# Weights split into halves once per call instead of once per head, and the loop over pairs of heads unrolled

### What is the reference?

```python
xp = jnp.transpose(x, (0, 2, 3, 1))                # x here: group-normalized, (4, 512, 64, 32)
xn = _layernorm(xp, gamma1, beta1)
qkv = xn @ w_qkv + b_qkv                           # w_qkv 512 x 1536
q, k, v = jnp.split(qkv, 3, axis=-1)
q, k, v = (to_heads(q), to_heads(k), to_heads(v))  # (b, 8, 2048, 64)
scores = jnp.einsum('bhqd,bhkd->bhqk', q, k) * scale
attn = jax.nn.softmax(scores, axis=-1)
o = jnp.einsum('bhqk,bhkd->bhqd', attn, v)
o = _layernorm(o, gamma2, beta2)
o = o @ w_out + b_out                              # w_out 512 x 512
o = o + xn
...
x = x + _L0_conv_ref(_gn(x), ...)
```

### Which lines change?

All of `w_qkv` and `w_out` is loaded into SBUF once, ahead of the first batch, split there into halves by ScalarE and GpSimd, and the halves are written to a DRAM scratch. Heads load both halves straight from the scratch into `w_halves`; `w_out`'s halves come from it too. The splits in the slots are gone. The loop over pairs is Python's, so that all four pairs are straight code on all engines; the loop over batches stays. The tiles `w_all`, `w_all_h` (32 KB a partition each) share their space with `xh`, `xl` and others that are written later.

```diff
+        with ExitStack() as shared:
+            w_all = shared.enter_context(nc.sbuf_tensor("w_all", [P, NK, 4 * C], F32))
+            w_all_h = shared.enter_context(nc.sbuf_tensor("w_all_h", [P, NK, 4 * C], F32R))
...
             def load_qk_weights(b_h, h):
                 sp.wait_ge(qk_lo, h * NT)
-                sp.wait_ge(wq_lo, h)
                 for i in range(2):
                     col = b_h * DH + i * C
-                    sp.dma_start(wq_raw[:, :, i * DH:(i + 1) * DH], w_v[:, :, bass.ds(col, DH)]).then_inc(wq_in, 16)
+                    for half in range(2):
+                        sp.dma_start(w_halves[:, half, :, i * DH:(i + 1) * DH].bitcast(F32),
+                                     w_dram[half, :, :, col:col + DH]).then_inc(wq_in, 16)
...
             def beside_last(b, slot, u):
-                if u == LOAD_WO:
-                    sp.wait_ge(turn_full, slot.h * NT + NT)
-                    sp.dma_start(wo_raw, wo_v).then_inc(wo_in, 16)
                 if u == LOAD_OB:
                     sp.wait_ge(pv_done, slot.units)
+                    sp.dma_start(wo_h.bitcast(F32), wo_dram[0]).then_inc(wo_in, 16)
+                    sp.dma_start(wo_l.bitcast(F32), wo_dram[1]).then_inc(wo_in, 16)
...
             load_x(0, 0)
+            for k in range(NK):
+                sp.dma_start(w_all[:, k, 0:3 * C], w_v[:, k, :]).then_inc(w_in[k], 16)
+                sp.dma_start(w_all[:, k, 3 * C:4 * C], wo_v[:, k, :]).then_inc(w_in[k], 16)
+            for k in range(NK):
+                sp.wait_ge(w_lo, k + 1)
+                for half, tile in enumerate((w_all_h[:, k, :].bitcast(F32), w_all[:, k, :])):
+                    sp.dma_start(w_dram[half, :, k, :], tile[:, 0:3 * C]).then_inc(w_out, 16)
+                    sp.dma_start(wo_dram[half, :, k, :], tile[:, 3 * C:4 * C]).then_inc(w_out, 16)
+            sp.wait_ge(w_out, 64 * NK)
...
             def batch(b, final=False):
+                sp.wait_ge(po_ready, b * (NT * NK))
                 load_qk_weights(0, b * HEADS)
...
-                with sp.Fori(0, HEADS // 2 - 1) as p:
+                for p in range(HEADS // 2 - 1):
...
         def _(pool):
...
-                if u == SPLIT_QK and slot.has_pair:
-                    split_qk(slot.h + 2)
-                if u == SPLIT_V and slot.has_pair and not slot.odd:
-                    split_v(slot.pair + 1)
...
+            for k in range(NK):
+                pool.wait_ge(w_hi, k + 1)
+                nc.gpsimd.tensor_tensor(w_all[:, k, :], w_all[:, k, :], w_all_h[:, k, :], ALU.subtract).then_inc(w_lo, 1)
             for t in range(3):
                 sum_squares(0, 0, t)
...
         def _(act):
...
             act.wait_ge(par_in, 80)
+            for k in range(NK):
+                act.wait_ge(w_in[k], 32)
+                nc.scalar.activation(w_all_h[:, k, :], w_all[:, k, :], ACT.Copy).then_inc(w_hi, 1)
             norm_first(0, 0)
+            act.wait_ge(w_out, 64 * NK)
...
         def _(dve):
...
             def beside_last(b, u):
-                if u in SPLIT_WO:
-                    k = SPLIT_WO[u]
-                    dve.wait_ge(wo_hi, b * NK + k + 1)
-                    nc.vector.tensor_tensor(wo_l[:, k, :], wo_raw[:, k, :], wo_h[:, k, :], ALU.subtract).then_inc(wo_lo, 1)
```

More of the change, by code:

```diff
@@ L58 @@
           {24 + 2 * t: t for t in range(NT)}]
-LOAD_WEIGHTS, SPLIT_QK, SPLIT_V = 16, 21, 23
+LOAD_QK, LOAD_V = 16, 16
 NM_TURN = {UPB * n + AHEAD: n + 1 for n in range(NT)}
 FOLD = {UPB * n + LAG: n - 1 for n in range(NT)}
-LOAD_WO, LOAD_OB, LOAD_Z = 1, 5, 14
-SPLIT_WO = {8 + k: k for k in range(NK)}
+LOAD_OB, LOAD_Z = 5, 14
 OUT_STATS = {UPB * t + LAG + 10 + i: (t, i) for t in range(NT - 1) for i in range(2)}
@@ L137, in program @@
     z_dram = nc.dram_tensor("z_scratch", (BATCH, P, NK, T), F32, kind="Internal").ap()
+    w_dram = nc.dram_tensor("w_scratch", (2, P, NK, 3 * C), F32, kind="Internal").ap()
+    wo_dram = nc.dram_tensor("wo_scratch", (2, P, NK, C), F32, kind="Internal").ap()
     o_dram = nc.dram_tensor("o_scratch", (BATCH, T, C), F32, kind="Internal").ap()
@@ L171, in program @@
         acc = sb("acc", [P, 2, W])
-        wq_raw = sb("wq_raw", [P, NK, P])
         w_halves = sb("w_halves", [P, 4, NK, P], F32R)
-        wv_raw = sb("wv_raw", [P, NK, P])
         wq_h, wq_l, wv_h, wv_l = (w_halves[:, i, :, :] for i in range(4))
@@ L207, in program @@
         qk_h, qk_l = rs[:, 0, :].bitcast(F32R), rs[:, 1, :].bitcast(F32R)
-        wo_raw = vt[:, :].rearrange("p (k w) -> p k w", w=W)
         wo_h = v_hl[:, 0, :, :].rearrange("p t c -> p (t c)").rearrange("p (k w) -> p k w", w=W)
@@ L227, in program @@
         z_ready, z_out, rows_set = sem("z_ready"), sem("z_out"), sem("rows_set")
-        wq_in, wq_hi, wq_lo = sem("wq_in"), sem("wq_hi"), sem("wq_lo")
-        wv_in, wv_hi, wv_lo = sem("wv_in"), sem("wv_hi"), sem("wv_lo")
+        w_in, w_hi, w_lo, w_out = [sem(f"w_in{k}") for k in range(NK)], sem("w_hi"), sem("w_lo"), sem("w_out")
+        wq_in, wv_in = sem("wq_in"), sem("wv_in")
         qk_full, qk_hi, qk_lo, dup_in = sem("qk_full"), sem("qk_hi"), sem("qk_lo"), sem("dup_in")
@@ L245, in program @@
         ob_in = [sem(f"ob_in{t}") for t in range(NT)]
-        wo_in, wo_hi, wo_lo = sem("wo_in"), sem("wo_hi"), sem("wo_lo")
+        wo_in = sem("wo_in")
         bn2_done, mv2_done, ve2_ready, std2_ready, inv2_ready = (sem("bn2_done"), sem("mv2_done"), sem("ve2_ready"),
@@ L266, in load_qk_weights @@
                 sp.wait_ge(qk_lo, h * NT)
-                sp.wait_ge(wq_lo, h)
                 for i in range(2):
                     col = b_h * DH + i * C
-                    sp.dma_start(wq_raw[:, :, i * DH:(i + 1) * DH], w_v[:, :, bass.ds(col, DH)]).then_inc(wq_in, 16)
+                    for half in range(2):
+                        sp.dma_start(w_halves[:, half, :, i * DH:(i + 1) * DH].bitcast(F32),
+                                     w_dram[half, :, :, col:col + DH]).then_inc(wq_in, 16)
                     sp.dma_start(b_qk[i * DH:(i + 1) * DH, :],
-                                 b_qkv[bass.ds(col, DH)].rearrange("(p o) -> p o", o=1)).then_inc(wq_in, 16)
+                                 b_qkv[col:col + DH].rearrange("(p o) -> p o", o=1)).then_inc(wq_in, 16)
             def load_v_weights(b_p, pair):
                 sp.wait_ge(vt_ready, pair * NT)
-                sp.wait_ge(wv_lo, pair)
                 col = b_p * P + 2 * C
-                sp.dma_start(wv_raw[:, :, :], w_v[:, :, bass.ds(col, P)]).then_inc(wv_in, 16)
-                sp.dma_start(b_v[:, :], b_qkv[bass.ds(col, P)].rearrange("(p o) -> p o", o=1)).then_inc(wv_in, 16)
+                for half in range(2):
+                    sp.dma_start(w_halves[:, 2 + half, :, :].bitcast(F32), w_dram[half, :, :, col:col + P]).then_inc(wv_in, 16)
+                sp.dma_start(b_v[:, :], b_qkv[col:col + P].rearrange("(p o) -> p o", o=1)).then_inc(wv_in, 16)
             def duplicate(h, s, t):
@@ L325, in beside_last @@
                 if u == LOAD_Z:
-                    sp.wait_ge(wo_lo, b * NK + NK)
+                    sp.wait_ge(turn_full, slot.h * NT + NT)
                     sp.wait_ge(z_out, b * (16 * NT) + 16 * NT)
@@ L348, in beside @@
                     store_heads(b, b_h + (-1 if q < 0 else 0), slot.h + (-1 if q < 0 else 0), q % NT)
-                if u == LOAD_WEIGHTS and slot.has_pair:
+                if u == LOAD_QK and slot.has_pair:
                     load_qk_weights(b_h + 2, slot.h + 2)
-                    if not slot.odd:
-                        load_v_weights(p + 1, slot.pair + 1)
+                if u == LOAD_V and not slot.odd and slot.has_pair:
+                    load_v_weights(p + 1, slot.pair + 1)
                 t = ended(QK_PROJ, u)
@@ L458, in batch @@
                 sum_squares(b, 0, 3)
[L459 to L462, removed]
+                for t in range(1, NT):
                     add_x(b, t)
@@ L473, in batch @@
                     nc.gpsimd.tensor_tensor(q_lm[s][DH:P, :], zeros, zeros, ALU.add).then_inc(rows_set, 1)
-                split_qk(b * HEADS + 1)
                 for slot, u in opening(b):
                     unit(slot, u)
-                with pool.Fori(0, HEADS // 2 - 1) as p:
+                for p in range(HEADS // 2 - 1):
                     for slot, u in turn(b, p):
@@ L493, in _ @@
         def _(act):
[L494 to L502, removed]
             def qk_halves(h, s, t, free, bank=BANK_PROJ):
@@ L550, in unit @@
                     v_halves(slot.h + 1, 1 - s, V_TURN[slot.odd][u - 1], slot.units)
[L551 to L554, removed]
                 act.wait_ge(pl_ready, slot.two_before(u))
@@ L585, in beside_last @@
             def beside_last(b, u):
-                if u in SPLIT_WO:
-                    k = SPLIT_WO[u]
-                    act.wait_ge(wo_in, b * 16 + 16)
-                    nc.scalar.activation(wo_h[:, k, :], wo_raw[:, k, :], ACT.Copy).then_inc(wo_hi, 1)
                 if u == OUT_STD:
@@ L629, in batch @@
```

(19 more changed lines are left out.)

### Where does the old version spend its time?

One profiled execution on the slowest core, in us unless ns is written; L12 is line 12 of the kernel. 1 busy time (PEld: TensorE's weight loads), 2 busy tenths in 40 slices (PEclk: granted clock), 3 DMA queues, 4 the chain that ended last, 5 costly groups with the idle time before them and its releaser, 6 DMA issues. The chain is left out here.

```text
span 3945.4 us, 65569 instructions
## 1 busy us (share of the span) xinstructions
PE 3655.5 (93%) x16432; PEld 2880.2 (73%) x16432; DVE 3249.6 (82%) x5454; ACT 2618.0 (66%) x3861; POOL 2705.9 (69%) x1148
## 2 busy tenths in 40 slices
PE   4999999998899999999879999999887999999988
PEld 2787877876578787876657878787665787778866
DVE  6888878897788888889778888888978887888885
ACT  2677767776367777777537777777753776777774
POOL 4677777774467777777357777777735777777772
PEclk8999999998899999999889999999988999999999
DMA  2212112121322212112232122211222222122122
GB/s 96 49 41 44 40 31 44 41 64 69 118 43 41 44 41 43 41 38 64 78 103 43 41 43 41 44 41 38 62 94 86 42 41 44 41 43 41 38 62 75
DMA packets 281638, 210.58 MB, mean 53 GB/s; under 512 B 191120, under 2 KB 207504, under 8 KB 279184
## 3 DMA queue, kind: packets, MB, share of 16 engines
q1 hardware_dynamic: 281232, 205.92, 21.1%
HBM read 65.05 MB, written 48.23 MB: 29 GB/s over the span
## 5 line engine op out<-in xcount | busy, mean ns | idle before, releaser
L438 POOL TENSOR_TENSOR pl<-probs,ph 128x1024 fp32r<-128x1024 f32 x1024 | 2449.8, 2403 | 869.6 <-ACT ph L564 864.0
L705 DVE TENSOR_REDUCE nm<-ps 128x1 f32<-128x512 f32 x2048 | 1389.8, 685 | 347.6 <-PE ps L1020 340.6
L560 ACT ACTIVATE probs<-ps 128x512 f32<-128x512 f32 x2048 | 1109.4, 593 | 464.6 <-PE ps L1069 425.0
L564 ACT ACTIVATE ph<-probs 128x1024 fp32r<-128x1024 f32 x1024 | 1085.9, 1060 | 302.6 <-PE ps L1050 289.1
L1049 PE MATMUL ps<-ph,v_hl 128*128 128x512 f32 x2048 | 828.3, 404 | 58.4 <-POOL pl L438 31.7
L1068 PE MATMUL ps<-q_hh,k_hl 128*128 128x512 f32 x2048 | 819.0, 400 | 31.3 <-issue 26.7
L1069 PE MATMUL ps<-q_lm,k_h 128*128 128x512 f32 x2048 | 811.8, 396 | 0.0
L1050 PE MATMUL ps<-pl,v_hl 128*128 128x512 f32 x2048 | 811.4, 396 | 0.0
L1020 PE MATMUL ps<-k_hl,q_hh 128*128 128x512 f32 x2048 | 702.6, 416 | 60.8 <-DVE nm L705 34.0
L723 DVE TENSOR_TENSOR ps<-ps,probs 128x512 f32<-128x512 f32 x896 | 620.6, 693 | 70.3 <-ACT probs L560 65.4
L727 DVE TENSOR_TENSOR ps<-ps,probs 128x512 f32<-128x512 f32 x896 | 620.0, 692 | 6.6
(11 more groups left out here) (105 smaller groups left out, 2832.6 us busy)
## 6 DMA issues: line engine op xcount, KB each, us to landing
q_hh<-rs SPq DMA_DIRECT2D x224, 128.0 KB, 2.3
k_hl<-rs SPq DMA_DIRECT2D x224, 128.0 KB, 2.4
xb<-in_x_dram SPq DMA_DIRECT2D x16, 1024.0 KB, 8.2
z_scratch<-xb SPq DMA_DIRECT2D x16, 1024.0 KB, 4.6
vt<-z_scratch SPq DMA_DIRECT2D x64, 256.0 KB, 3.0
out_dram<-vt SPq DMA_DIRECT2D x64, 256.0 KB, 3.1
k_h<-rs SPq DMA_DIRECT2D x112, 128.0 KB, 2.4
q_lm<-rs SPq DMA_DIRECT2D x112, 128.0 KB, 2.4
```

Source lines behind the costliest of these rows:

```text
L438: nc.gpsimd.tensor_tensor(pl[:, u % 2, :], probs[:, u % 2, :], ph[:, u % 2, :], ALU.subtract).then_inc(pl_ready, 1)
L560: e = nc.scalar.activation(probs[:, u % 2, i * W:(i + 1) * W], ps[:, BANK_S[(2 * u + i + 64 * s) % 3], :], ACT.Exp, scale=SCALE).then_inc( ...
L564: nc.scalar.activation(ph[:, u % 2, :], probs[:, u % 2, :], ACT.Copy).then_inc(ph_ready, 1)
L705: nc.vector.tensor_reduce(nm4[:, q % 2, i, kc:kc + 1], ps[:, BANK_MX[n % 2], :], op=ALU.max, axis=AX.X, negate=True).then_inc(mx_free[n % ...
```

### How long did it take before?

| | before |
|---|---|
| time, median of 3 runs | 3950.65 us (3946.09 to 3952.14) |
| the profiled execution | 3947.13 us, its span 3945.4 us |
| PE busy | 3655.5 us (93%) |
| DVE busy | 3249.6 us (82%) |
| ACT busy | 2618.0 us (66%) |
| POOL busy | 2705.9 us (69%) |
| mean granted clock of TensorE | 0.964 |
| DMA packets, bytes | 281638, 210.58 MB |

### What was expected?

TensorE was taken to set the pace where the heads run, other engines' work mostly not costing time. Back edges, splits and start summed to 3950.65 - 37 - 8 + 10 = 3916 us, range 3896 to 3938 us.

### What happened to the run time?

The kernel now needs 1.8% less time.

The changed kernel took 3878.72 us (median of 4, 3877.48 to 3881.28) against 3951.03 us before: ratio 0.982, 95% interval 0.9803 to 0.9837. That is 72 us less, twice what was forecast.

What follows compares the result with a forecast made beforehand.

Steps and rivals of the forecast that it cites:

- Where the kernel is bound: Where the heads run: TensorE sets the pace, busy 194 of 200 us, so its idle time is paid in full.
- Back edges, 8 x 4.6 = 37 us: Loop over pairs: unrolling removes eight back edges, whose stops (26.7 us together) and 1.3 us of slow clock each cost 37 us.
- Straight code is fetched in time: Unrolled loop over pairs: long straight stretches show no stop like a back edge's, so none was expected; no separate size.
- case to the other side: Straight code of four pairs fetched too slowly, stops in more than 12 places, start costing 20 us: about 3965 us; slower 0.05.
- Splits, 8 us: Slots of the heads: removing the weight splits from GpSimd and ScalarE saves 2 us a batch, 8 us.
- w_out's split, head 7 and the openings: The split of w_out leaves the slots and two small splits leave each batch's opening; no separate saving stated for head 7.
- Start, +10 us: Ahead of the first batch: square root 8 us later, normalization up to twice its 5.12 us; counted as +10 us.
- two splits that leave the opening: Opening of each batch: two small splits leave its chain, counted within the start's +10 us.

### Why was the prediction wrong?

The main cause of the measured 72 us (35 us were forecast): the hardware loop over pairs of heads had stopped TensorE at eight back edges, and GpSimd's splits of weights had delayed it in 24 of the 32 slots (a slot is one head, in 32 units of scores and probabilities times v). By the starts of the units in the two traces the first is worth 46.9 us, the second 25.2 us; the first batch's start gives 14.9 us back, and the rest (openings of the batches, last slots) is 12 us more of gain. The loop unrolled alone took 45 us off the kernel before, and the splits made once alone 35 us.

- **Where the kernel is bound: right.** It was said that TensorE's pace decides in the slots and that its idle time is paid in full. With the loop unrolled and nothing else changed, only the units that held the stops became shorter.
- **Back edges, 8 x 4.6 = 37 us: mechanism right, term too small.** It measured 46.9 us (46.8 us in these units, 45 us of the kernel's time, with the loop unrolled alone). The stop of 3.3 us was read rightly; the clock's fall behind it was put at 1.3 us, from the first back edge only, where it was 1.7 us: the eight units around that back edge took 5.0 us more than after the change. Behind the second, third, sixth and seventh the granted clock stayed at 0.50 for twice as long, and their units took 6.7 us more.
- **Straight code is fetched in time: right.** No wait without a releaser appeared in front of the scores of the unrolled pairs. The forecast's case to the other side, 3965 us by twelve such stops in straight code, did not come about; it had counted 3.3 us for each and left out the 1.3 us of clock that the forecast itself put behind a back edge, with which it would be 3981 us.
- **Splits, 8 us: this is the step that failed.** It was reasoned that work of other engines is mostly hidden behind a TensorE that is busy 97% of the time, and that all its waits for GpSimd's remainders came to 31.7 us, so 2 us a batch. The splits cost 25.2 us, 6.3 us a batch. The average over a slot hid that its units differ: in the changed kernel those with projections or a fold (the step that finishes the output of 512 queries) are 2.9 to 5.7 us long, the others 2.3 to 3.0 us, and GpSimd needs 2.40 us for the remainders of each. All splits stood in front of the remainders of units of 2.3 to 2.7 us. With an idle pass of 1.29 us put back on GpSimd in those places 20.9 us of the 25.2 us returned, with one of 1.04 us 15.0 us, and with ScalarE's 0.62 us passes 0.3 us. The remaining 4 us stand in the unit where the projection of v begins, which had waited for its own low half, by the trace; no run took that wait away alone. The matmuls' wait for GpSimd's remainders was also the wrong measure: it fell by only 16.6 us (31.7 to 15.1 us). TensorE's weight loads wait for the same remainders in a row of their own, and that row fell by 25.4 us (76.5 to 51.1 us).
- **w_out's split, head 7 and the openings: left too small.** They were within those 8 us; the traces have 2.7 us in head 7, where `w_out` was split, and 8.8 us between batches, 3 us an opening. The 2.7 us lie inside a spread: head 7 took 422.4 to 428.4 us in the six kernels without that split and 431.1 and 437.4 us in the two with it. Neither part was taken apart further, so their cause is open.
- **Start, +10 us: nearly right.** 14.9 us later to the first scores. The copies of the weights stand ahead of the square root on ScalarE, which was forecast to cost 8 us: VectorE's normalization began 6.1 us later (its wait for ScalarE grew from 1.61 to 8.06 us). GpSimd's subtractions beside that normalization cost 14.21 - 5.12 = 9.1 us, not up to 5 us; without them the kernel took 3870.11 us, 9 us less. Of these 15.2 us only 0.3 us came back before the first scores, where the forecast had taken off 3 us for two splits that leave the opening.
- **The sum.** 37 + 8 - 10 = 35 us was forecast, and 72 us measured. The 37 us between them are 10 us from the clock, 17 us from the splits in the slots, some 12 us from openings, last slots and scattered units, less 5 us at the start, and 3 us by which the medians differ more than the profiled spans. So 10 us were missed by a cost read at one of eight places, and 17 us by work that the forecast had assumed to be hidden; for the 12 us the cause was not shown.

### What carries over to other kernels?

A hardware loop's back edge cost the engine that sets the pace its stop and the slow clock behind it, here 5.0 or 6.7 us together, so read several of them, not the first. By these runs, work of a side engine is hidden only where the step it stands in is longer than that engine's own work of the step: compare the lengths unit by unit, not the share of busy time, and side work belongs in the long units (not tried here). What is moved ahead of a loop still stands in someone's queue there: here it delayed a square root by 6 us and stretched a normalization by 9 us, which the 25 us of gain had to pay first.

### What was not expected of the hardware?

- The same kind of stop (2.8 to 3.7 us without a releaser) was followed by no fall of the granted clock in three of eight cases in the kernel with the halves made once and the loop kept, and by a fall at all eight in the kernel before. The eight units around a stop took 28.7 to 29.2 us without the fall, 30.4 to 32.2 us with it. The length of the stop alone does not decide: the three without a fall were 2.8, 3.4 and 2.9 us long, those with one 3.1 to 3.7 us. What decides was not found.
- A GpSimd subtraction of 128x512 took 1.04 us where both inputs were the same tile and 1.29 us where they were two, the second in fp32r; a sum of two different parts of one float32 tile, also 128x512, took 1.26 us. The difference reached TensorE in full in the units behind the pass of the odd heads (3.12 against 3.36 us).
- VectorE's 128x2048 pass with per-partition constants went from 1.34 us to 5.5 us beside GpSimd's subtractions, which themselves went from 4.5 to 5.5 us, while transfers at 400 GB/s beside it cost it nothing (5.11 us for the four passes).
- ScalarE loads a table of 1.28 us for its copies and another at 28.92 us before the square root, where the kernel before had one load ahead of it.
